# The scan's queues in a deeper software pipeline: one layer of a two-layer network on one core

## The chip, the cores and the metric

The kernel runs on one core of a Trainium2 chip. The metric is the device time of one execution in microseconds (us). TensorE is PE below (PEld is its weight load), VectorE is DVE, ScalarE is ACT, GpSimd is POOL and SyncE is SP.

## The reference, cut to what matters

Eight sequences of 512 tokens with 128 features go through a mixture of experts, a Mamba-2 scan, the same mixture of experts again, and then through a dense feed-forward, an attention and a dense feed-forward (called the tail here). The change is in the scan and in what lies around it.

```python
x = x + 0.5 * moe(layernorm(x))          # 64 experts, 8 per token, at most 128 tokens each
x = x + scan(layernorm(x))               # below
x = x + 0.5 * moe(layernorm(x))
...                                      # dense feed-forward, attention, dense feed-forward

def scan(u):                             # u: (8, 512, 128); 4 heads of 64, state of 128
    z, xBC, dt_raw = split(u @ in_proj_w.T)
    x, B, C = split(silu(conv_b + sum(conv_w[:, k] * shifted(xBC, k) for k in range(4))))
    dt = softplus(dt_raw + dt_bias)
    y = ssd(x, dt, -exp(A_log), B, C) + x * D
    y = y * silu(z)
    y = y * rsqrt(mean(y * y) + EPS) * norm_w
    return y @ out_proj_w.T

def ssd(x, dt, A, B, C):                 # per head, per chunk; a = dt * A, acs = cumsum(a)
    y = ((C @ B.T) * exp(acs_i - acs_j) * dt_j, causal) @ x
    state = state * exp(acs_end) + B.T @ (x * dt * exp(acs_end - acs))
    return y + (C * exp(acs)) @ state_before
```

## The kernel before

A sequence is four tiles of 128 tokens; `x` with all 32 tiles stays on the chip. `moe_layer` gathers the tokens of each expert from a table in memory and adds the results to two tables of sums by indirect DMAs of POOL (L494). `scan_and_route` reads the sums back, adds them to `x`, runs the scan with chunks of 128 tokens, and beside it does the routing for the second mixture (norm, transposition, logits, choice of experts, places), whose results `moe_layer` then uses. `dense_tail` ends the kernel. Each of these is a block: all engines meet at its end. At the end of `moe_layer` POOL waits until the last sums have landed (L497, L498). `clear_semaphores` (L2386) is a block of its own in which POOL clears the semaphores of finished blocks; it stands ahead of the second `moe_layer` and ahead of the tail.

Within `scan_and_route` the order of work is written out by hand, one queue for each engine, each a loop over sequences `b` from -1 to 7. An engine runs its queue strictly in order; semaphores make it wait for what the others hand over. For one sequence the work is this, with the names of the code.

- `join` (DVE, L1343) adds the two loaded tables of sums to `x`; `moments`, POOL's `inverse_root` and ACT's `normalise` make the normed `xn`; PE's `turn` transposes it, ACT keeps it as `xT`.
- `project_steps`, `project_feature`, `project_x`, `project_z` are PE's projections of the sequence; `conv_b` (DVE) and `tap_c`, `add_taps` (ACT, POOL) are the convolutions; `squash_*` apply silu; `turn_x`, `turn_b` transpose.
- `start_time_steps` and `time_steps` (DVE, L1374, 13 small instructions linked one after the other) make `dt` and `a`, with an exponential of ACT in between.
- `rows(b, k)` (PE, L1027) makes the running sums of `a` along the row for tile `k`: four f32 products per tile, 16 per sequence. `add_up` makes them along the column, `keep_sums` (DVE) keeps them. ACT's `exponentials` make `decay` and `reach`; `mask_cb` and `weigh_scores` (DVE) make the scores; POOL's `weigh_x`, `scale_c`, `scale_state` make `xdt`, `xend`, `c_scaled` and `scaled`.
- Tile by tile: `grow` (PE) and `advance` (DVE, L1430) carry the state on; `mix` (PE, L1106) makes `y_up`; `gate` (DVE, L1441) adds the skip (`skipped`) and multiplies with z; `squares` (ACT); `project_out` (PE, L1122) makes the output and the mean square in the one bank `out_up`; `measure` (DVE), `inverse_rms` (POOL) and `finish` (DVE, L1465) bring it into `x`. `project_out(n)` waits until `finish(n - 1)` is done.
- Routing: `route_moments`, `route.inverse_root`, `route.normalise`, `route.turn`, `route.keep` once per sequence; then per step of two sequences (8 tiles) `route.project`, `squash`, `add_bias`, `score_groups`, `rank_groups`, `choose_experts`, `run_ahead`, `count`, `mask`, `invert`, `weigh`, `keep_places`, `split_digits`, `keep_digits`.

PE's results other than `y_up`, `grow_up` and `out_up` go to five banks in turn, in the order that `fill_order` lists (L780). `Fills.claim` lets PE wait until the reader of the bank's previous holder is done:

```python
        if self.previous[key] is not None:
            done, value = self.emptied(*self.previous[key])
            pe.wait_ge(done, value)
```

In the loops the body of `b` holds the late tiles of sequence `b` and the early work of sequence `b + 1`; the last tile's output product of `b - 1` and its routing norm are in it too.

## Time and profile before

| | us |
|---|---|
| median of 3 runs (1210.84 to 1213.71) | 1212.01 |
| the profiled execution | 1210.2 |
| its span, first to last instruction | 1208.5 |
| first routing and loads | 0 to 90 |
| experts, first time | 90 to 312 |
| scan with second routing | 312 to 683 |
| experts, second time | 683 to 910 |
| tail | 910 to 1208.5 |

| engine | busy, us | share of the span |
|---|---|---|
| PE | 780.9 | 65% |
| DVE | 674.5 | 56% |
| ACT | 418.8 | 35% |
| POOL | 707.0 | 59% |

The shares are averages over stages with different limits. What a change in the scan is worth is read from the rows of the scan alone: from the busy time of each engine in a stretch, and from what an engine waits for there. The granted clock is that of PE, as a share of its full clock.

### The profile page before, as it was taken

The page shows a single profiled execution, that of the slowest core. Times are in us where ns is not written, and L with a number is a line of the kernel's source. Part 1 is how long each engine was busy: PE and PEld are TensorE (multiplying, and loading weights), DVE is VectorE, ACT ScalarE, POOL GpSimd, SP SyncE. Part 2 cuts the span into 40 slices and gives each one's busy share as a digit, 9 for nine tenths or more (in the row PEclk, how much of TensorE's full clock was granted, in tenths as well). Part 3 has the DMA queues.
Part 4 walks back from the last instruction along what each step waited for, and adds up shares of the span by engine and source line. Part 5 has one row for each costly group of instructions (what it writes and reads, how often), then busy time and mean ns, then how long its engine had stood idle before and what let it go on. Part 6 is the DMA issues. An engine that isn't in the chain of part 4 may idle for free. (4 is left out here: it accounts for less than half of the span.)

```text
span 1208.5 us, 15283 instructions
## 1 busy us (share of the span) xinstructions
PE 780.9 (65%) x4595; PEld 517.1 (43%) x4614; DVE 674.5 (56%) x2301; ACT 418.8 (35%) x943; POOL 707.0 (59%) x727
## 2 busy tenths in 40 slices
PE   3415556545378888788783256645543789999886
PEld 3304333323156565565573133333222455555545
DVE  5876344422255776768755644443213487777664
ACT  3411111111266666684662011111103444444332
POOL 4435888888144545463743178888872576666550
PEclk9999666766589999899975566776666899999998
DMA  7216555553200000000001134444433000000000
GB/s 238 62 30 165 116 103 99 110 118 63 59 18 1 27 27 4 24 27 9 9 10 30 40 78 82 80 87 79 85 44 88 1 18 27 27 10 10 9 9 18
DMA packets 84385, 64.72 MB, mean 54 GB/s; under 512 B 16976, under 2 KB 81360, under 8 KB 84304
## 3 DMA queue, kind: packets, MB, share of 16 engines
q1 hardware_dynamic: 59440, 42.69, 12.0%
q0 software_dynamic: 24576, 20.99, 11.4%
q8 instruction: 38, 0.62, 0.2%
q14 instruction: 43, 0.35, 0.1%
q10 hardware_dynamic: 288, 0.07, 0.0%
HBM read 38.09 MB, written 25.62 MB: 53 GB/s over the span
## 5 line engine op out<-in xcount | busy, mean ns | idle before, releaser
L494 POOL DMA_INDIRECT sums<-moe_y,moe_rows x128 | 206.1, 1610 | 46.0 <-issue 30.4
L477 POOL DMA_INDIRECT moe_xg<-table,moe_rows x128 | 128.1, 1001 | 61.0 <-issue 32.4
L630 PE MATMUL moe_bank<-ident,moe_xg 128*128 128x128 f32 x128 | 38.2, 394 | 120.6 <-DMA moe_xg<-table,moe_rows 120.6
L576 DVE TENSOR_TENSOR moe_h<-moe_bank,moe_sil 128x128 f32<-128x128 f32 x64 | 18.6, 291 | 168.8 <-ACT moe_sil L736 162.7
L705 ACT ACTIVATE moe_xgT<-moe_bank 128x256 f32<-128x256 f32 x64 | 24.5, 383 | 239.7 <-PE moe_bank L630 239.7
L583 DVE TENSOR_SCALAR moe_y<-moe_bank,moe_xg 128x128 f32<-128x128 f32 x128 | 40.4, 347 | 76.8 <-PE moe_bank L689 64.7
L978 POOL TENSOR_TENSOR ssm_rms<-ssm_ms,minus_half 128x1 f32<-128x1 f32 x32 | 21.8, 682 | 100.0 <-DVE ssm_ms L1462 100.0
L630 PEld LDWEIGHTS moe_bank<-ident,moe_xg 128*128 128x128 f32 x128 | 16.8, 184 | 134.7 <-DMA moe_xg<-table,moe_rows 133.1
L669 PE MATMUL moe_bank<-moe_xgT,moe_w 128*64 128x128 f32 x512 | 59.0, 370 | 22.7 <-ACT moe_xgT L705 22.7
L1866 PE MATMUL tail_sums_up<-tail_vk,upto 128*128 128x512 f32 x128 | 64.6, 629 | 13.7 <-DVE tail_weighted L2167 11.4
L1763 POOL TENSOR_TENSOR tail_vk<-tail_qkv 128x1024 f32<-128x1024 f32 x32 | 62.5, 1952 | 3.3 <-POOL tail_qkv L1746 2.9
L669 PEld LDWEIGHTS moe_bank<-moe_xgT,moe_w 128*64 128x64 f32 x512 | 37.8, 183 | 59.0 <-ACT moe_xgT L705 38.2
L1061 PE MATMUL ssm_fill<-ssm_xT,ssm_tap_w 128*128 128x512 f32 x128 | 59.0, 604 | 0.0
L689 PE MATMUL moe_bank<-moe_w,moe_h 64*128 64x128 f32 x256 | 40.9, 406 | 21.5 <-DVE moe_h L576 21.5
L1746 POOL TENSOR_TENSOR tail_qkv<-tail_qkv,att_qkv_bias 128x384 f32<-128x384 f32 x32 | 32.4, 1013 | 37.7 <-ACT tail_qkv L2004 37.7
L1844 PE MATMUL tail_fill<-tail_down_w,tail_f_h 128*128 128x128 f32 x384 | 48.9, 286 | 8.3 <-DVE tail_f_h L2134 8.2
L2134 DVE SCALAR_TENSOR_TENSOR tail_f_h<-tail_fill,tail_f_sil 128x512 f32<-128x512 f32 (+1 forms) x51 | 33.1, 656 | 36.6 <-ACT tail_f_sil L1998 28.3
L1844 PEld LDWEIGHTS tail_fill<-tail_down_w,tail_f_h 128*128 128x128 f32 x384 | 46.2, 199 | 10.8 <-issue 6.1
L1998 ACT ACTIVATE tail_f_sil<-tail_fill 128x512 f32<-128x512 f32 (+1 forms) x51 | 29.1, 570 | 56.6 <-PE tail_fill L1837 54.9
L188 POOL TENSOR_TENSOR route_ahead<-route_ahead,route_pick 128x64 bf16<-128x64 bf16 x64 | 21.9, 341 | 35.4 <-DVE route_pick L273 31.0
L2185 DVE TENSOR_REDUCE tail_inside<-tail_weighted 128x128 f32<-128x1024 f32 x32 | 39.0, 1218 | 3.9 <-DVE tail_weighted L2167 3.8
L2167 DVE TENSOR_TENSOR tail_weighted<-tail_sums_up,tail_qkv 128x512 f32<-128x512 f32 x64 | 40.9, 680 | 0.0
(283 smaller groups left out, 2214.9 us busy)
## 6 DMA issues: line engine op xcount, KB each, us to landing
moe_w<-in_w SPq DMA_DIRECT2D x64, 192.0 KB, 2.5
sums<-zeros SPq DMA_DIRECT2D x44, 192.0 KB, 2.7
table<-route_xn SPq DMA_DIRECT2D x16, 256.0 KB, 2.4
ssm_part<-sums SPq DMA_DIRECT2D x16, 256.0 KB, 3.5
tail_part<-sums SPq DMA_DIRECT2D x16, 256.0 KB, 3.3
table<-route_score SPq DMA_DIRECT2D x8, 256.0 KB, 2.5
moe_xg<-table,moe_rows POOLq DMA_INDIRECT x128, 2.7
sums<-moe_y,moe_rows POOLq DMA_INDIRECT x128, 3.4
```

The source lines that it names most:

```text
L477: pool.indirect_dma_start(xg[p][k][:, :], None, moe.table[:, :], bass.IndirectOffsetOnAxis(ap=rows[:, e:e + 1], axis=0)).then_inc(gathered ...
L494: pool.indirect_dma_start(moe.sums[k][:, :], bass.IndirectOffsetOnAxis(ap=rows[:, e:e + 1], axis=0), y[r % 2][k][:, :], None, compute_op=A ...
L583: dve.tensor_scalar(y[p][k][:, :], down[k][:, 0:P], xg[r % ring][k][:, P + e:P + e + 1], None, ALU.mult).then_inc(y_ready, 1)
L630: last = pe.transpose(gathered_up[:, k * P:(k + 1) * P], xg[p][k][:, 0:P], c.ident[:, :])
L669: last = pe.matmul(gate_up[k * E:(k + 1) * E, m * CAP:(m + 1) * CAP], w123[p][:, m * P + k * E:m * P + (k + 1) * E], xgT[q][:, k * CAP:(k ...
L689: last = pe.matmul(down[k][:, 0:P], h[q][k * E:(k + 1) * E, :], w123[p][k * E:(k + 1) * E, 2 * P:3 * P], start=True, stop=True)
L1061: last = pe.matmul(up[:, :], tap_w[:, j, m * P:(m + 1) * P], xT[b % 2][:, j:j + SEQ], start=(j == 0), stop=(j == TAPS - 1))
L1763: pool.tensor_tensor(vk[n % 2][:, :, :, :], values, keys, ALU.mult).then_inc(vk_ready, 1)
L1844: last = pe.matmul(up[:, tile(k)], ffn[s].h[:, m, tile(k)], down_w[:, m, :], start=(m == 0), stop=(m == HM - 1))
L1866: pe.matmul(sums_up[m][:, :], c.upto[:, :], sides[:, m * 512:(m + 1) * 512], start=True, stop=True).then_inc(summed, 1)
L2167: dve.tensor_tensor(weighted[:, m * AH // 2:(m + 1) * AH // 2, :, :], sums_up[m][:, :].rearrange("p (h v n) -> p h v n", v=AD, n=AD), quer ...
L2185: dve.tensor_reduce(inside[n % 2][:, :].rearrange("p (h v) -> p h v", v=AD), weighted[:, :, :, :], AX_X, ALU.add).then_inc(inside_ready, 1)
```

## The change

The five queues of `scan_and_route` are written anew. Each loop now runs over 14 or 15 rounds (`b` from -3, -2 or -1 to 11), and a round `b` holds work of up to six sequences: POOL joins `b + 3`, DVE takes the moments of `b + 2`, PE projects `b`, scores and first tiles are those of `b - 1`, late tiles and outputs of `b - 2`, routing of `b - 2` to `b - 4`. `at(b)` leaves out what doesn't exist. Besides:

- `out_up` has two banks, in turn by tile; `project_out(n)` waits for `finish(n - 2)`. The fills have four banks in place of five.
- `join` is POOL's. `weigh_x` and the new `weigh_end` are queued tile by tile. `gate` is split into `skip` and `gate`. The statistics for the routing are taken tile by tile (`measure_tile`).
- In `time_steps` three instructions become `scalar_tensor_tensor` with the same tile as second input; `a_neg` is kept at full width.
- `rows` is left as it is, with 16 f32 products per sequence.
- `STEP_AT` sets the routing steps: three of two sequences, then the last two sequences singly (five steps in place of four); every routing instruction takes `r.many(q)` tiles.
- At the end of `moe_layer` POOL no longer waits for the last sums; SP waits for them ahead of the loads of the scan and of the tail. The blocks that cleared semaphores are gone; POOL clears them at the start of the next block. The experts' output tiles `y` are allocated for the whole program.
- Some waits are added where a buffer's reader is now further away (`keep_x`, `squash_x`, `squash_z`, `mask_cb`, `weigh_end`).

The core of the diff:

```diff
+STEP_AT = {1: 0, 3: 1, 5: 2, 6: 3, 7: 4}
...
-        banks = [bank(f"fill{k}") for k in range(5)]
-        y_up, grow_up, out_up = bank("y_up"), bank("grow_up"), bank("out_up")
+        banks = [bank(f"fill{k}") for k in range(4)]
+        y_up, grow_up, out_up = bank("y_up"), bank("grow_up"), [bank(f"out_up{k}") for k in range(2)]
...
         @block.sync
         def _(sp):
             route = RouteSync(sp, rt)
+            for k in range(CHAINS):
+                sp.wait_ge(before.added[k], E // CHAINS * 16)
...
+            load(6)
+            route.write_rows(0)
+            load(7)
+            route.write_rows(1)
...
             def project_out(n):
+                up = out_up[n % 2]
                 pe.wait_ge(y_ready, n + 1)
-                pe.wait_ge(x_done, n)
+                if n >= 2:
+                    pe.wait_ge(x_done, n - 1)
...
+            for b in range(-1, 12):
+                if at(b):
+                    project_steps(b)
+                if at(b - 2):
+                    rows(b - 2, 3)
+                    grow(b - 2, 1)
+                if at(b - 1):
+                    add_up(b - 1)
+                    turn_b(b - 1)
+                if at(b - 2):
+                    mix(b - 2, 1)
+                if at(b - 1):
+                    rows(b - 1, 0)
+                if at(b - 2):
+                    grow(b - 2, 2)
+                if at(b - 1):
+                    compare(b - 1)
+                    rows(b - 1, 1)
+                if at(b - 2):
+                    mix(b - 2, 2)
+                    project_out(TILES * (b - 2) + 0)
+                    project_out(TILES * (b - 2) + 1)
+                if at(b - 3):
+                    route.turn(b - 3, fills.claim(pe, ("route_xn", b - 3, 0)))
+                if at(b):
+                    project_feature(b, 1)
+                    project_feature(b, 0)
+                if at(b - 1):
+                    rows(b - 1, 2)
+                if at(b - 2):
+                    mix(b - 2, 3)
...
+                if at(b):
+                    project_x(b, 0)
+                if at(b - 1):
+                    grow(b - 1, 0)
+                if at(b):
+                    project_x(b, 1)
+                if at(b - 1):
+                    mix(b - 1, 0)
+                if at(b - 2):
+                    project_out(TILES * (b - 2) + 2)
+                if at(b + 1):
+                    turn(b + 1)
...
             def time_steps(b):
-                link(dve.tensor_scalar(s2[:, :], u[:, :], 2.0, None, ALU.add))
+                link(dve.scalar_tensor_tensor(out=s2[:, :], in0=u[:, :], scalar=2.0, in1=u[:, :], op0=ALU.add, op1=ALU.max))
                 link(dve.reciprocal(s[:, :], s2[:, :]))
-                link(dve.tensor_tensor(s[:, :], s[:, :], u[:, :], ALU.mult))
+                link(dve.scalar_tensor_tensor(out=s[:, :], in0=s[:, :], scalar=1.0, in1=u[:, :], op0=ALU.mult, op1=ALU.mult))
...
-                link(dve.tensor_scalar(q[:, :], s2[:, :], 1.0 / 15.0, None, ALU.mult))
+                link(dve.scalar_tensor_tensor(out=q[:, :], in0=s2[:, :], scalar=1.0 / 15.0, in1=s2[:, :],
+                                              op0=ALU.mult, op1=ALU.min))
...
-            for k in range(CHAINS):
-                pool.wait_ge(added[k], n_pairs * 16)
...
+        pairs = [slice(q * T2, (q + 1) * T2) for q in range(STEPS)]
+        halved = pairs[:-1] + [tiles(SEQS - 2), tiles(SEQS - 1)]
...
-                    clear_semaphores(nc)
```

## Rows read from the trace of the kernel before

**Rows 1.** The page: the chain that ended last, shares of the span by engine.

```profile
PE 14%; DVE 4%; issue 2%; ACT 2%; POOL 1%; DMA 0%; DVEq 0%; POOLq 0%; ACTq 0%; SPq 0%
```

**Rows 2.** Busy by stretch: length, PE, PEld, DVE, ACT, POOL, granted clock, DMA share, GB/s.

```profile
312.00:683.00 371.00, 270.45 (x1589) 193.38 (x1592) 239.65 (x789) 215.35 (x457) 173.07 (x229) 0.84 0.08 21
```

**Rows 3.** The same view: four stretches of the scan.

```profile
415.00:451.00 36.00, 31.02 (x198) 22.00 (x199) 23.46 (x75) 25.87 (x55) 17.85 (x23) 0.95 0.08 23
492.00:572.00 80.00, 64.20 (x391) 45.38 (x391) 58.05 (x195) 53.45 (x114) 43.31 (x56) 0.91 0.05 14
612.00:650.00 38.00, 24.29 (x164) 20.74 (x162) 25.98 (x93) 16.85 (x41) 17.48 (x22) 0.67 0.06 15
650.00:683.00 33.00, 6.38 (x23) 4.48 (x24) 16.39 (x61) 7.62 (x13) 11.83 (x23) 0.50 0.10 25
```

**Rows 4.** Waits of PE, 492 to 572: total us, times, longest us.

```profile
PE ssm_grow_up L1103 <- POOL ssm_xend L957: 5.0, 2, 3.9
...
PE ssm_y_up L1117 <- DVE ssm_skipped L1449: 2.5, 1, 2.5
PE ssm_out_up L1126 <- DVE x L1467: 2.4, 2, 1.2
```

**Rows 5.** Timeline around the block ends: start, us, engine, line, tiles, idle before.

```profile
304.90 1.55 POOL L494 DMA_INDIRECT sums<-moe_y,moe_rows  x1 [0.45 <-issue]
312.31 0.15 POOL L163 MEMSET route_ahead<- 128x64 bf16 x1 [5.85 <-POOLq L376]
...
902.07 1.55 POOL L494 DMA_INDIRECT sums<-moe_y,moe_rows  x1 [0.45 <-issue]
910.42 18.54 SPq L1712 DMA_DIRECT2D tail_part<-sums  x10
```

**Rows 6.** Instructions of a line: duration ns min/median/max, first and last start us.

```profile
L376 POOLq DRAIN  x2: 3636/3644/3652, 308.4 to 905.5; - x2
...
L2399 POOLq EVENT_SEMAPHORE_RANGE_CLEAR  x3: 302/352/764, 682.1 to 909.3; - x3
```

**Rows 7.** Timeline of DVE: the first sequence's masked scores.

```profile
344.26 0.69 DVE L1416 TENSOR_TENSOR ssm_cb<-ssm_fill,upto 128x512 f32<-128x512 f32 x1
```

**Rows 8.** Instructions of a line, as above: joins, and parts of the time steps.

```profile
L1346 DVE TENSOR_TENSOR x<-x,ssm_part x8: 680/681/692, 316.0 to 566.7; 128x512 f32<-128x512 f32 x8
L1741 POOL TENSOR_TENSOR x<-x,tail_part x7: 1253/1272/1274, 919.1 to 1084.7; 128x512 f32<-128x512 f32 x7
...
L1376 DVE TENSOR_SCALAR ssm_s<-ssm_u x8: 164/1234/1239, 331.2 to 595.8; 128x16 f32<-128x16 f32 x8
L1378 DVE TENSOR_TENSOR ssm_s<-ssm_s,ssm_u x8: 174/842/905, 331.7 to 597.3; 128x16 f32<-128x16 f32 x8
L1382 DVE SCALAR_TENSOR_TENSOR ssm_q<-ssm_q,ssm_s x48: 174/176/1183, 332.3 to 600.5; 128x16 f32<-128x16 f32 x48
L1389 DVE TENSOR_TENSOR ssm_a<-ssm_dt,ssm_a_neg x8: 174/174/177, 336.7 to 601.3; 128x16 f32<-128x16 f32 x8
```

**Rows 9.** Timeline from the last `x` of the scan to its end.

```profile
649.18 0.35 DVE L1467 SCALAR_TENSOR_TENSOR x<-ssm_out_up,ssm_rms,x 128x128 f32<-128x128 f32 x1 [0.66 <-POOL ssm_rms L978]
...
656.31 3.65 PE L314 MATMUL ssm_fill<-gate_w,route_xT 128*128 128x64 f32 x16 [0.78 <-ACT route_xT L347]
...
666.32 0.69 DVE L250 TENSOR_TENSOR route_beats<-route_g 128x512 bf16<-128x512 f32 x1
...
670.02 1.11 DVE L264 MAX8 route_top<-route_choice 128x8 f32<-128x64 f32 x8
...
673.88 2.99 POOL L188 TENSOR_TENSOR route_ahead<-route_ahead,route_pick 128x64 bf16<-128x64 bf16 x8 [10.64 <-DVE route_pick L273]
...
680.75 1.15 ACT L367 ACTIVATE route_digit_bf<-route_digit 128x512 bf16<-128x512 int32 x2 [2.10 <-DVE route_digit L293]
```

**Rows 10.** Groups of PE, 415 to 451: busy us, mean ns, idle before.

```profile
L1117 PE MATMUL ssm_y_up<-ssm_score,ssm_xdt 128*64 128x128 f32 x32 | 3.8, 324 | 1.5 <-issue 1.5
...
L1130 PE MATMUL ssm_out_up<-ones,ssm_square 128*128 128x1 f32 x13 | 1.8, 231 | 0.0
```

More of the change, by code:

```diff
@@ L446, in _ @@
             wait_table(sp, rt)
+        stale = released_semaphores(c)
         @block.gpsimd
         def _(pool):
+            for first, end in stale:
+                pool.sem_clear(range(first, end))
             if not routed:
@@ L2281, in start @@
             nc.semaphore("eps_made") as eps_made, nc.Block() as block:
+        c.released |= {made.num, masked.num, eps_made.num}
         @block.sync
@@ L2383, in attention_weights, with new_semaphore, released_semaphores @@
     return wt
-def clear_semaphores(nc):
-    used = sorted(int(n) for n in nc.released_uncleared_semaphores)
-    runs = []
+def new_semaphore(nc, ctx, c, name):
+    made = ctx.enter_context(nc.semaphore(name))
+    ctx.callback(c.released.add, made.num)
+    return made
+def released_semaphores(c):
+    used, runs = sorted(c.released), []
+    c.released.clear()
     for n in used:
@@ L2394, in clear_semaphores @@
             runs.append([n, n + 1])
-    with nc.Block() as block:
-        @block.gpsimd
-        def _(pool):
-            for first, end in runs:
-                pool.sem_clear(range(first, end))
+    return runs
 def finish(nc, x, out, background):
```

726 lines of the change are left out of this document (366 added, 360 removed).

## The prediction

> **What bounds the kernel now.** I read first the chain that ended last: its shares add up to about a quarter of the span and all name the last stage, so it says nothing of the stage that the change rewrites [rows 1]. So I went by stretches. The scan with the second routing takes 371 of 1208.5 us, and in it no engine is near full: PE 270, DVE 240, ACT 215, POOL 173 us busy [rows 2]. Then I cut the scan finer. In the 36 us of one sequence without a routing step (415 to 451) PE is busy 31.0, DVE 23.5, ACT 25.9, POOL 17.9. In the 80 us of two sequences with one routing step (492 to 572) PE is busy 64.2, DVE 58.1, ACT 53.5, POOL 43.3 [rows 3]. PE is the busiest, and what costs time is its idle share: 5 us per sequence there, 7.9 here. The clock granted in these stretches is 0.95 and 0.91, so most of it is spent at the higher of the two levels. The end is worse: 612 to 650 has PE busy 24 of 38 at 0.67, and 650 to 683 has PE busy 6 of 33 and DVE 16, a bare chain. The waits say why: PE stops for `xend`, for `skipped`, for `x` [rows 4]. Each engine runs its queue in order, and a queue holds one sequence's links so close together that each waits for the link before it. The period from the first `a` (336.7) to the eighth (601.3) is 264.6/7 = 37.8 us [rows 8].
>
> **The change, part by part.** The axis below is the profiled execution's; it took 1210.2 us, 1.7 over its span and 1.8 under the median of 1212.0. I take the difference off the median.
>
> Block ends. POOL issues the last scatter at 304.90 for 1.55, yet the scan's first instruction runs at 312.31; for the tail it is 902.07 and 910.42 [rows 5]. In between lie a wait for the landing, a POOL drain of 3.64 and, where semaphores are cleared, a block of its own [rows 6]. The change moves the wait to SP, just ahead of the loads, and the clears into POOL's queue. The drain starts at 308.4 by its row, so 308.4 - 306.45 = 1.9 us lies ahead of it, and I take 1.75 of this. At the tail it is 905.5 - 903.6 = 1.9, plus about 0.9 for the block that cleared (910.42 less 905.5 + 3.64 = 909.1, less some 0.4 of barrier): 2.75. Ahead of the expert stage the same block goes, two clears of 0.30 and 0.35 and an estimated 0.35 of meeting: 1.0. Bounds: if the drain itself holds until the landing, only the clears go, 1.9 in all; if it shrinks, up to 3.6 more at each of two places. Behind SP's new wait are the loads only, which need the sums anyway, and at the scan the table's rows, needed two rounds later. POOL's clears (0.30 to 0.76) stand ahead of its first join, which waits longer than that for the load. SP's queue now has seven loads ahead of the first table row; each waits for a join that POOL makes three rounds ahead, and the last table write is half as large as before and still has the search for rows to land in: nothing for either.
>
> First sequence. Its join goes from DVE (0.68 twice) to POOL (1.27 twice by the tail's rows) [rows 8]: +1.2, on the path once. Later joins stand three sequences ahead and are covered. First `a` at 336.7 - 1.75 + 1.2 = 336.
>
> The time-step chain. Three of its instructions become scalar-tensor forms with two inputs. Today the first, a one-input form, has a shortest of 164 ns and a median of 1234, the third, of two inputs, 174 and 842; the scalar-tensor form has a median of 176 but a longest of 1183 [rows 8]. So no form is safe from being stretched, and I take no gain. Bounds: -1.7 us of DVE per sequence (the stretching of the first and third, 1.07 and 0.67, goes) and +10.5 (the first rival).
> The Trainium skill (SBUF — State Buffer, Who interferes with whom) says that VectorE with two SBUF inputs and GpSimd reading SBUF exclude one another for the whole instruction. By it the rewriting frees nothing and POOL's joins add collisions; the 842 agrees. Going by it changes a chance, not this sum.
>
> The steady period. Work on PE stays: 64.2/2 = 32.1 per sequence. The sums stay 16 products per sequence, at no cost. Of the 15.8 idle in those 80 us, the rows name 5.0 for `xend`, 2.5 for `skipped`, 2.4 for `x` [rows 4]. In the new queues `xend` is made tile by tile, with the first one ahead of POOL's join and most of PE's x projection; `skipped` is split from the gate and stands ahead of other DVE work; two out banks let a product start two tiles before `x` is finished. I walked one period through the queues with the trace's durations: DVE, ACT and POOL reach each handover before PE asks. The tightest that I found are the growths of tiles 1 and 2: the sums, `b_tok`, a mixing and the rows of step sums lie between them on PE, an estimated 4 us, and DVE must add the state in that time (0.4). What is late next is DVE in a sequence with a routing step: 58.1 - 23.5 = 34.6, less 1.4 of join, 33.2. So I put back a third of the old idle, 2.4: a period of 34.5. Bounds: no idle, 32.1; all of it, 40.
>
> Filling. The second `a` needs the first sequence's PE work, which today ends with `cb` at 344.3 [rows 7], then two feature products, the convolution and the time steps, together some 10: 355. The third `a` comes after a round without the late part of a sequence. That part on PE is 10.5 of the 31 (four rows, without the first tile's mixing a little less) [rows 10]; with its sums and growth about 11 goes, so 20 busy, and with waits 27 (bounds 20 and 34.5). Then five periods of 34.5: the eighth `a` at 355 + 27 + 172.5 = 554.5, against 601.3.
>
> Emptying. From the eighth `a`, 0.8 of a period to the next round's start (28), that round without its early part 26, and 10 until `x` is finished: 64, against 649.2 - 601.3 = 47.9 now. So a deeper pipeline gives back 16. The lower bound is 26, DVE's busy time in 612 to 650 [rows 3]. That is 618.5, against 649.2.
>
> Last routing. From the last `x` at 649.18 to the last digits, 680.75 + 1.15, are 32.7 us of chain over 8 tiles; it becomes 4 tiles, the other 4 having gone ahead. Half of the logits' 3.65 goes (1.8), of MAX8's 1.11 and the replacements behind it (1.5), of the eight sums' 2.99 (1.5) [rows 9]; some 0.28 for each of six DVE rows like 666.32, 0.55 for two on POOL, 0.25 for four on ACT (3.8); 1.4 in which DVE splits the earlier digits, and 0.6 of statistics taken tile by tile. Together 10.6; the earlier step's inversion comes in between, +0.7. Left: 22.8. Scan's end at 641.
>
> Sum: 681.9 - 641 = 40.9 less, with the tail's 2.75 and the clears' 1.0, 44.6. 1212.0 - 44.6 = 1167. The formula behind it: end = 441 + 5.8 x period.
>
> **Rivals.** *VectorE takes over.* Its two-input instructions meet POOL, which is busier: 43.3 + 5.1 in two sequences, and over 0.7 of a 34.5 us period. The time steps, weighing and gating are 21 such instructions per sequence; at 0.67 each for three quarters of them DVE gains 10.5, and 33.2 becomes 43.7 in rounds with a routing step, against 34.5 in the others: 39 on the mean. It decides once DVE's gain exceeds the 1.3 us that lie between 33.2 and 34.5. For: the 842. Against: DVE has 12 us to spare in rounds without a step, and what it loses there costs nothing. End 667; 1193.
> *Filling and emptying aren't light.* Latency, not work, sets them: 28, 34.5, 34.5 and 13 in place of 19, 27, 26 and 10. End 669; 1195. For it speaks 650 to 683, where a chain runs with everything idle.
> *Slower: four fill banks.* One bank goes from the fills to the out product, so each claim on PE waits for the reader of the fill four places back, not five. There are 18 claims per sequence. The end stays where it is, and the kernel is slower beyond, from a period of (681.9 + 3.75 - 441)/5.8 = 42.2, that is PE idle of 10.1 or 0.56 us per claim. At a period of 45 it is 1228. Against: no row of today's waits on PE is the claim of a bank.
> The Trainium skill (Perfetto Trace Analysis, Matmuls) advises rotating independent products through PSUM banks so that reading out overlaps the next; cutting the fills' rotation goes against it. No row shows four banks.
> *Better.* PE gapless at 32.1, DVE's stretching gone, the drain shorter: end 620, 7 us at the block ends; 1145.
>
> **Chances.** Forecast 0.48, with its own range 1152 to 1184 (period 33 to 36.5, filling and emptying 5 us either way). VectorE 0.20, heavy ends 0.12, better 0.10, four banks 0.07, and 0.03 that the parts cancel. The range from 1147 to 1199 leaves out the slower case, the cancelling and the better one beyond its edge. A measurement of this kernel tells about 0.2% from no change, 2.4 us. Faster 0.89, same 0.03, slower 0.08.
>
> **What would show it.** Right: `a` every 33 to 36 us in the middle, PE over 0.9 busy there at a granted clock of at least 0.95, the `xend`, `skipped` and `x` waits gone from PE, the last routing chain at about 23 us, the scan's first instruction 1.75 earlier after the last scatter. VectorE's case: time-step rows of 0.8 to 1.2 us and PE waiting for `score` or `y`. Four banks: PE waits on fills, released by ACT's or DVE's reading. The forecast is wrong if the middle's period stays above 37, or if the first three and the last two rounds take as long as full ones.

## The result, and the profile after

The changed kernel takes 1125.72 us (median; 1123.82 to 1126.53), the kernel before beside it 1211.87. The ratio is 0.9285, 95% interval 0.9269 to 0.9302: 86 us less. The forecast was 1167, a gain of 45, with a range from 1147 to 1199. The direction held; the gain is nearly twice the forecast and the time lies below the range. The profiled execution took 1125.82, its span 1124.1.

Busy time by stretch, changed kernel (length, then PE, PEld, DVE, ACT, POOL with their instructions, granted clock, DMA share, GB/s). The first line answers [rows 2], the others [rows 3]: two sequences without a routing step, two sequences with one, one more, the emptying of the pipeline, the last routing.

```profile
312.70:602.00 289.30, 243.29 (x1592) 177.84 (x1596) 242.44 (x796) 210.03 (x460) 195.59 (x248) 0.90 0.10 26
384.00:411.10 27.10, 27.10 (x191) 20.00 (x190) 23.38 (x71) 23.70 (x54) 20.56 (x25) 1.00 0.11 31
411.10:439.70 28.60, 28.60 (x204) 21.50 (x203) 24.67 (x73) 25.59 (x56) 21.76 (x26) 1.00 0.04 10
439.70:501.80 62.10, 58.00 (x400) 42.59 (x401) 58.04 (x191) 51.20 (x113) 46.78 (x59) 1.00 0.06 14
501.80:533.30 31.50, 30.05 (x200) 21.32 (x199) 29.38 (x105) 23.50 (x53) 21.19 (x29) 1.00 0.03 9
533.30:578.50 45.20, 36.44 (x283) 31.07 (x283) 40.46 (x142) 30.31 (x65) 31.25 (x43) 0.81 0.07 19
578.50:600.00 21.50, 4.20 (x16) 2.77 (x16) 15.49 (x71) 5.15 (x12) 8.52 (x16) 0.50 0.13 31
```

Three things are to be seen. PE is busy all of the time in a round without a routing step. In the two rounds from 439.7 to 501.8, of which the first has a step, DVE is busy 58.04 of 62.10 us, and PE as long, 58.00. And PE's busy time for the whole scan is 243.3, where it was 270.5 with as many instructions (1592 and 1589): the instructions stayed, their time did not.

PE's waits of the changed kernel, 439.7 to 533.3 (total us, times, longest). They answer [rows 4]: `xend` and `x` are gone, 1.0 of `skipped` is left, no row exceeds 1.7.

```profile
PE ssm_fill L1109 <- DVE ssm_cb L1474: 1.7, 2, 1.3
PE ssm_fill L341 <- POOL route_ahead L188: 1.6, 1, 1.6
PE ssm_y_up L1173 <- DVE ssm_skipped L1508: 1.0, 1, 1.0
PE ssm_y_up L1173 <- POOL ssm_xdt L998: 1.0, 1, 1.0
PE ssm_grow_up L1159 <- DVE ssm_state L1495: 0.2, 1, 0.2
```

Timeline of the changed kernel around the scan's start and the tail's start (start, us, engine, line, tiles, idle before). It answers [rows 5].

```profile
307.23 1.55 POOL L515 DMA_INDIRECT sums<-expert_y,moe_rows  x1 [0.30 <-issue]
313.05 0.15 POOL L162 MEMSET route_ahead<- 128x64 bf16 x1 [4.27 <-POOLq L393]
...
821.11 1.55 POOL L515 DMA_INDIRECT sums<-expert_y,moe_rows  x1 [0.30 <-issue]
826.61 1.48 SPq L1774 DMA_DIRECT2D tail_part<-sums  x3
```

From the last scatter to the scan are 5.82 us, to the tail 5.50; before, 7.41 and 8.35.

The eight `a` (line 1444 of the changed kernel) start at 338.6, 359.2, 383.8, 411.1, 439.7, 474.1, 501.8 and 533.3. The scan's end on the same timeline: the first product of each of the two rounds behind the eighth `a`, the last `x`, the last digits.

```profile
534.86 1.05 PE L1086 MATMUL ssm_fill<-upto,ssm_a 128*128 128x128 f32 x8
...
552.80 1.14 PE L1086 MATMUL ssm_fill<-upto,ssm_a 128*128 128x128 f32 x8
...
578.29 0.35 DVE L1531 SCALAR_TENSOR_TENSOR x<-ssm_out_up,ssm_rms,x 128x128 f32<-128x128 f32 x1
...
600.93 0.72 ACT L384 ACTIVATE route_digit_bf<-route_digit 128x256 bf16<-128x256 int32 x2 [1.36 <-DVE route_digit L311]
```

The forecast's steps beside this, in us (the experts ahead of the scan ended 2.3 later in this execution, so the first line counts from the scan's first POOL instruction):

| step | forecast | measured | difference |
|---|---|---|---|
| scan's start to the first `a` | 25.4 | 25.5 | 0.1 |
| first to third `a` | 46 | 45.2 | -0.8 |
| five periods, to the eighth `a` | 172.5 | 149.5 | -23.0 |
| emptying, to the last `x` | 64 | 45.0 | -19.0 |
| last routing, to the last digits | 22.8 | 23.4 | 0.6 |

Two steps failed, by 42 us together, and the others held. The experiments ask why.

### The profile page after: what moved, and what is told of

It is laid out like the page before. It is cut to its first block and busy times, and to the rows that moved or that the text cites. A ratio compares the mean times of both kernels' runs of the same rounds, so it can differ in the third digit from the quotient of the medians.

```text
span 1124.1 us, 15523 instructions
## 1 busy us (share of the span) xinstructions
PE 755.7 (67%) x4597; PEld 501.9 (45%) x4616; DVE 675.0 (60%) x2308; ACT 413.5 (37%) x946; POOL 732.0 (65%) x746
## 3 DMA queue, kind: packets, MB, share of 16 engines
q1 hardware_dynamic: 59456, 42.69, 12.8%
## 5 line engine op out<-in xcount | busy, mean ns | idle before, releaser
L515 POOL DMA_INDIRECT sums<-expert_y,moe_rows x128 | 208.5, 1629 | 46.8 <-issue 31.7
L601 DVE TENSOR_SCALAR expert_y<-moe_bank,moe_xg 128x128 f32<-128x128 f32 x128 | 40.5, 347 | 74.0 <-PE moe_bank L707 64.0
L687 PE MATMUL moe_bank<-moe_xgT,moe_w 128*64 128x128 f32 x512 | 59.4, 372 | 22.7 <-ACT moe_xgT L723 22.7
L1116 PE MATMUL ssm_fill<-ssm_xT,ssm_tap_w 128*128 128x512 f32 x128 | 58.4, 600 | 0.0
L707 PEld LDWEIGHTS moe_bank<-moe_w,moe_h 64*128 64x128 f32 x256 | 25.7, 245 | 34.6 <-DVE moe_h L594 31.8
```

Of the source, the lines that this page charges most:

```text
L515: pool.indirect_dma_start(moe.sums[k][:, :], bass.IndirectOffsetOnAxis(ap=rows[:, e:e + 1], axis=0), y[r % 2][k][:, :], None, compute_op=A ...
L687: last = pe.matmul(gate_up[k * E:(k + 1) * E, m * CAP:(m + 1) * CAP], w123[p][:, m * P + k * E:m * P + (k + 1) * E], xgT[q][:, k * CAP:(k ...
L707: last = pe.matmul(down[k][:, 0:P], h[q][k * E:(k + 1) * E, :], w123[p][k * E:(k + 1) * E, 2 * P:3 * P], start=True, stop=True)
L1116: last = pe.matmul(up[:, :], tap_w[:, j, m * P:(m + 1) * P], xT[b % 2][:, j:j + SEQ], start=(j == 0), stop=(j == TAPS - 1))
```

## The experiments

Each run stands beside runs of the kernel before on its chip, and ratios are to these. The changed kernel's is 0.9285; a difference of 0.001 is 1.2 us, and a run's gain or loss in us below is its ratio's difference from 0.9285 in this measure.

### What sets the rounds

Two taps of four:

```diff
-                for j in range(TAPS):
+                for j in (2, 3):
                     last = pe.matmul(up[:, :], tap_w[:, j, m * P:(m + 1) * P], xT[b % 2][:, j:j + SEQ],
-                                     start=(j == 0), stop=(j == TAPS - 1))
+                                     start=(j == 2), stop=(j == 3))
```

> The changed kernel, with two of the four taps of the x convolution left out: 8 of TensorE's 204 records of one sequence, each 0.456 us, so 3.65 us less per sequence and nothing less on any other engine. The output is that of a convolution with two taps. Theory: TensorE sets the rounds without a routing step (27.3 to 28.6 us between two a, no idle), VectorE those with one (34.4 and 31.5). Then the first kind falls until ScalarE or VectorE (23.4 to 23.7 busy) sets it, to some 25.5, the second kind stays; with a little at the end, 12 to 16 us less: about 1112. Rival, a handover sets the rounds and TensorE only looks full: 0 to 3 us less. Rival, the clock: with TensorE idle a tenth of the time the granted clock falls to 0.91 to 0.95, as in the kernel before, the records that are left take longer and half of the gain goes: about 1119.

The same products twice:

```diff
-                for j in range(TAPS):
+                for j in 2 * list(range(TAPS)):
```

> The changed kernel, with the products of the x convolution made twice over into the same bank: TensorE 7.3 us more per sequence, nothing else. Theory: TensorE sets all rounds, its busy time between the first and the eighth a (about 190 of 195 us) grows by 7 x 7.3 = 51, so the time by 45 to 55: about 1176; the rounds come to 35 to 37 us, with and without a routing step alike. Rival, TensorE has room in every round: less than 25 us more.

Less on DVE:

```diff
-                for j in range(TAPS - 2, -1, -1):
+                for j in (0,):
...
-                for n in (13, 11, 9, 7, 5, 3):
+                for n in (5, 3):
```

> The changed kernel, with less work on VectorE: two of the three shifted taps of the B convolution (0.75 us each) and four of the six polynomial terms of the time steps (0.28 each) left out, 2.6 us per sequence. The output is that of the shortened sums. Theory: only rounds in which VectorE is full gain, those with a routing step (34.4 and 31.5 us), and the first a, which waits for this chain; the rounds of 27.3 to 28.6 stay, as TensorE sets them: 6 to 10 us less, about 1118. Rival, VectorE sets all rounds: 2.6 x 8 = 21 less, 1105. Rival, TensorE sets all: only the first a, 2.6 less, 1123.

Measured: two taps 0.9226 (0.9201 to 0.9251), 7 us less where 12 to 16 were expected; twice 0.9645 (0.9616 to 0.9673), 44 more, just under the expected 45; less on DVE 0.9264 (0.9238 to 0.9289), 2.5 less where 6 to 10 were expected, and the interval can't tell it from nothing. Busy time by stretch, two taps: one round without a routing step, then two of which the first has one.

```profile
382.70:408.90 26.20, 24.67 (x184) 18.82 (x183) 23.66 (x73) 23.74 (x56) 20.62 (x25) 1.00 0.11 32
436.30:498.60 62.30, 54.99 (x372) 42.74 (x371) 57.95 (x192) 49.23 (x111) 46.65 (x59) 0.89 0.05 14
```

The same, products twice:

```profile
397.70:431.90 34.20, 34.20 (x206) 23.06 (x205) 23.91 (x72) 23.74 (x54) 20.82 (x25) 1.00 0.08 25
467.40:538.00 70.60, 70.56 (x430) 48.17 (x429) 59.55 (x192) 49.14 (x110) 46.59 (x59) 1.00 0.05 13
```

The same, less on DVE:

```profile
380.60:407.80 27.20, 27.20 (x189) 19.87 (x187) 22.39 (x66) 23.71 (x54) 20.84 (x25) 1.00 0.11 31
436.40:498.20 61.80, 58.97 (x395) 43.48 (x395) 57.03 (x180) 50.76 (x113) 46.71 (x59) 0.97 0.06 14
```

With 7.3 us more on PE a round without a step grows from 27.3 to 34.2, nearly one for one: PE sets it. With 3.65 less it falls by 1.1 only, to 26.2, so the expected 25.5 was too low: PE now stands still for 1.5 us, and in this round and the next (408.9 to 436.3) its waits are 1.7 us for the state that DVE adds and 1.3 ahead of `y_up`. The two rounds from 436.3 to 498.6 give back nothing (62.3 against 62.1): DVE is busy there as before (57.95), while PE stands still more and its clock falls to 0.89. The 7 us are what the clock rival named (about 1119), but its mechanism wasn't seen where the gain was to come from: in the rounds without a step the clock stayed at 1.00. With 2.6 us less on DVE per sequence the rounds without a step don't move (27.2), the two from 436.4 to 498.2 lose 0.3; the first `a` comes 1.2 us sooner after the joining (20.5 in place of 21.7). So PE sets the rounds without a step, as the theory said, but in those with one the room is smaller than it said: to lighten PE or DVE alone gives next to nothing. That fits two engines that bind together, or a chain of handovers through both; no run lightens both, so this stays open.

### Why PE's work shrank

The first trial was on the kernel before: 11 products per sequence that nobody reads, put ahead of its stalls.

```diff
+            def spare(up, many):
+                for _ in range(many):
+                    pe.matmul(up[:, 0:P], c.upto[:, :], c.upto[:, :], start=True, stop=True)
...
                 up = fills.claim(pe, ("steps", b, 0))
+                spare(up, 3)
...
             def grow(b, k):
+                if k == 0:
+                    pe.wait_ge(state_ready, (TILES - 1) * b)
+                    spare(grow_up, 5)
...
             def mix(b, k):
+                if k == 0:
+                    pe.wait_ge(skip_ready, n)
+                    spare(y_up, 3)
```

> The kernel before, with 11 products per sequence that nobody reads (128x128, two constants, into a bank that is overwritten next), put just ahead of TensorE's waits: five before the first growth, three before the first mixing, three before the steps' projection; some 3 us of the 5 to 8 us in which TensorE idles. All else is as before. Theory: part of TensorE's busy time in the kernel before was the price of its stalls. Kept busy, the granted clock between the first and the eighth a rises from 0.90 to 0.97 or more, the kernel's own records there take 8 to 15 us less, and the time goes down or stays, 1200 to 1214, with more work. Rival, the records cost what they cost and the stalls have nothing to do with it: no change of the clock, and the time goes up by what the spare products outlast the waits, 3 to 12 us: 1215 to 1224.

Measured: ratio 0.9998 (0.9979 to 1.0017). First `a` to eighth, the kernel with spare products: all of PE, then the spare products alone (PE, PEld).

```profile
339.50:608.20 268.70, 234.85 (x1473) 172.85 (x1471) 186.68 (x583) 174.97 (x378) 135.52 (x174) 0.93 0.06 17
339.50:608.20 268.70, 21.10 (x154) 19.42 (x154) 0.93 0.06 17
```

The kernel before, same stretch:

```profile
336.70:601.30 264.60, 217.00 (x1319) 152.85 (x1318) 180.44 (x583) 175.19 (x378) 135.55 (x173) 0.93 0.06 17
```

21 us of added work cost no time, and the kernel's own records take 234.9 - 21.1 = 213.8 in place of 217.0. But the clock over the whole stretch did not rise: 0.93 as before (the 0.90 that the expectation starts from counts from the scan's start). By the round it is split. One round without a step: the kernel before, the kernel with spare products, the spare products alone (PE, PEld).

```profile
406.50:442.70 36.20, 30.29 (x190) 21.17 (x190) 23.65 (x75) 24.28 (x56) 18.00 (x23) 0.95 0.08 23
407.70:442.80 35.10, 31.17 (x212) 22.93 (x212) 24.71 (x75) 24.22 (x56) 18.05 (x23) 1.00 0.08 24
407.70:442.80 35.10, 3.02 (x22) 2.77 (x22) 1.00 0.08 24
```

Here the theory holds: the clock rose to 1.00, and the same 190 records of the kernel itself take 31.17 - 3.02 = 28.15 in place of 30.29. From the fourth `a` to the eighth it fails: 165.4 us at a clock of 0.90 in place of 158.6 at 0.92. The spare products didn't cover the other stalls (the waits for `x` are 8.8 us in the kernel before and 8.9 here). So the run as a whole doesn't decide between the two theories.

So I went the other way, and put one stall back into the changed kernel.

```diff
                     route.turn(b - 3, fills.claim(pe, ("route_xn", b - 3, 0)))
+                if at(b - 1):
+                    grow(b - 1, 0)
                 if at(b):
                     project_feature(b, 1)
...
                     project_x(b, 0)
-                if at(b - 1):
-                    grow(b - 1, 0)
                 if at(b):
                     project_x(b, 1)
```

> The changed kernel; in TensorE's queue the first growth of a sequence is moved ahead, from between the two x convolutions to just behind the turning of the routing's rows. There its xend is not yet made: in the round from 411 to 440 it is ready at 428.05, and TensorE comes to it at 424.96, so TensorE stalls some 3.1 us once per round. No work is added. Theory: a stall costs more than its length, because the granted clock falls with it and because the first records behind a stall take longer. Then the clock between the first and the eighth a falls from 1.00 to 0.97 or less, TensorE's busy time there rises from 189 by 6 or more, and the rounds without a routing step grow by 4 to 6 us, the others by 1 to 4: 1150 to 1160. Rival, only the stall: clock 1.00, busy time as it was, 3.1 us in each round without a step and none in the others, since there VectorE is full: some 16 us more, 1140 to 1144.

Measured: 0.9646 (0.9613 to 0.9679), 44 us more, beyond both theories. First `a` to eighth with the early growth, by stretch:

```profile
337.10:567.90 230.80, 201.94 (x1243) 143.00 (x1243) 167.52 (x535) 163.42 (x361) 141.20 (x173) 0.91 0.05 15
```

PE's waits in it:

```profile
PE ssm_grow_up L1159 <- POOL ssm_xend L1007: 28.8, 7, 6.2
```

Its feature products (duration ns min/median/max, first and last start):

```profile
L1109 PE MATMUL ssm_fill<-ssm_xT,ssm_in_w x28: 592/1061/1061, 348.3 to 557.2; 128*128 128x512 f32 x28
```

The changed kernel's answers to the first and the last of these, by stretch:

```profile
338.60:533.30 194.70, 189.14 (x1264) 136.79 (x1264) 172.94 (x535) 163.91 (x364) 141.66 (x175) 1.00 0.06 17
```

And its feature products:

```profile
L1109 PE MATMUL ssm_fill<-ssm_xT,ssm_in_w x28: 590/593/697, 345.6 to 518.3; 128*128 128x512 f32 x28
```

The stretch grew by 36.1 us. Idle time makes 28.9 - 5.6 = 23.3 of it (230.8 less 201.9, against 194.7 less 189.1), the rest, 12.8, is busy time: the same products, at a clock of 0.91 in place of 1.00. The feature products, which come right behind the stall, take 1061 ns in the median where they took 593. The stall itself was longer than expected, 4.1 us in the mean against 3.1, and the emptying lost 9.3 more (54.3 us from the eighth `a` to the last `x`).

Still open was whether the clock or the moved order made the busy time. The next run keeps order and waits and fills the stall:

```diff
             def grow(b, k):
+                if k == 0:
+                    pe.wait_ge(state_ready, (TILES - 1) * b)
+                    spare(grow_up, 13)
```

> The kernel with the early growth, and in each of its stalls 13 products that nobody reads (128x128, constants, some 3.6 us at the higher level, into the growths' bank ahead of the growth). The kernel's own products, their order and what they wait for are those of the early growth, which took 1170.3 with stalls of 28.8 us in the middle, a clock of 0.91 there and TensorE busy for 201.9 us. Theory: the 13 us of busy time beyond the stalls are the clock's, which falls because TensorE stands still. With the stalls filled the clock in the middle comes back to 0.98 or more, TensorE's own records (without the 7 x 3.6 us of spare ones) go back to 187 to 192 us, and the time falls by 8 to 15 though 25 us of work are added: 1155 to 1162. Rival, the busy time comes from the moved order, not from the standing still: the time stays at 1168 to 1173, own records at 200. Rival, spare work costs: above 1174.

Measured: 0.9495 (0.946 to 0.9529), 18 us less than with the empty stall, more than the expected 8 to 15. With the stall filled, first `a` to eighth: all work, then the spare products alone (PE, PEld).

```profile
339.50:555.30 215.80, 207.53 (x1432) 155.66 (x1431) 168.59 (x534) 163.16 (x361) 140.47 (x172) 1.00 0.06 16
339.50:555.30 215.80, 21.75 (x182) 20.87 (x182) 1.00 0.06 16
```

Its feature products:

```profile
L1113 PE MATMUL ssm_fill<-ssm_xT,ssm_in_w x28: 590/592/593, 350.4 to 544.6; 128*128 128x512 f32 x28
```

And PE's waits in that stretch:

```profile
PE ssm_grow_up L1166 <- POOL ssm_xend L1007: 5.3, 5, 1.8
PE ssm_grow_up L1082 <- DVE ssm_state L1502: 2.8, 2, 1.7
```

The clock is back at 1.00, the feature products at 592 ns, PE's own records at 207.5 - 21.8 = 185.8. The stretch is 21.1 us longer than in the changed kernel, and the spare work in it is 21.75. So in the changed kernel the moved order costs nothing in this stretch; the standing still costs its own length and a lower clock behind it. That is shown. The Trainium skill (TensorE: Matmul & The Clock Gate, Part 1: The HAM clock gate) says that the lower of the two levels is the default and that activity of the array lifts it; by that rule products without use can pay, and these two runs agree: a ratio of 0.9646 without them, 0.9495 with them.

That the kernel before paid the same price stands in its own trace. In the 80 us of [rows 3] its clock is at the lower level three times; the first follows a wait of 3.9 us for `xend`.

```profile
498.50:505.40 6.90, 5.57 (x30) 4.80 (x28) 1.55 (x3) 5.81 (x15) 2.84 (x3) 0.51 0.00 0
542.90:546.30 3.40, 3.40 (x10) 1.72 (x11) 2.98 (x15) 1.68 (x5) 2.90 (x3) 0.50 0.00 0
566.80:570.20 3.40, 3.40 (x14) 1.93 (x10) 3.15 (x14) 0.93 (x3) 0.22 (x1) 0.50 0.02 5
```

PE is busy 12.4 us in them. At twice the clock this work would take about half, an estimate by the two levels: 64.2 - 6.2 = 58.0, which is what the changed kernel shows (58.00).

### The parts beside

The kernel before with the block ends alone:

```diff
             route = RouteSync(sp, rt)
+            for k in range(CHAINS):
+                sp.wait_ge(before.added[k], E // CHAINS * 16)
...
-            for k in range(CHAINS):
-                pool.wait_ge(added[k], n_pairs * 16)
```

> The kernel before, with only the ends of the blocks changed: the wait for the last scatter-adds goes from POOL's queue to SP's, ahead of the next stage's loads, and the clearing of semaphores goes into the next block. The scan's queues, banks and routing steps are those of before. The forecast took 1.75 us at the scan, 1.0 ahead of the second experts and 2.75 at the tail: 5.5, ratio 0.9955. Rival, POOL's drain itself holds until the scatter-adds have landed: 1.9, ratio 0.998. Rival, the drain shrinks: up to 9, ratio 0.993.

Measured: 0.996 (0.9943 to 0.9977), 4.8 us less; the forecast's 5.5 lies well inside, the rivals' 1.9 and 9 outside. Timeline of POOL and, at the tail, SP:

```profile
307.71 1.55 POOL L515 DMA_INDIRECT sums<-expert_y,moe_rows  x1 [0.30 <-issue]
313.53 0.15 POOL L162 MEMSET route_ahead<- 128x64 bf16 x1 [4.27 <-POOLq L393]
...
903.55 1.55 POOL L515 DMA_INDIRECT sums<-expert_y,moe_rows  x1 [0.49 <-issue]
909.04 6.27 SPq L1736 DMA_DIRECT2D tail_part<-sums  x6
```

From the last scatter 5.82 us to the scan and 5.49 to the tail, to a hundredth what the changed kernel shows.

The last two sequences as one step again:

```diff
-STEP_AT = {1: 0, 3: 1, 5: 2, 6: 3, 7: 4}
+STEP_AT = {1: 0, 3: 1, 5: 2, 7: 3}
```

> The changed kernel, with the last two sequences routed as one step of eight tiles, as before the change; the queues are as in the changed kernel. The forecast took 9.9 us of gain for the single routing, all of it in the chain from the last x to the last digits. Theory: the chain goes from 23.4 back to some 32 to 33 us and nothing else changes: 8 to 11 us more, 1134 to 1137. Rival: in the last two rounds VectorE is busy 40.5 of 45 us, part of it the seventh sequence's step; without it the last x comes up to 5 us sooner, and only 3 to 6 us are lost, 1129 to 1132.

Measured: 0.9325 (0.9292 to 0.9358), 4.8 us more than the changed kernel; by the two intervals this is uncertain by 4.5. Its timeline, last `x` and last digits:

```profile
577.97 0.35 DVE L1530 SCALAR_TENSOR_TENSOR x<-ssm_out_up,ssm_rms,x 128x128 f32<-128x128 f32 x1
...
607.95 1.15 ACT L384 ACTIVATE route_digit_bf<-route_digit 128x512 bf16<-128x512 int32 x2 [2.10 <-DVE route_digit L311]
```

The last `x` comes as before (577.97 and 578.29), so the rival falls. The chain is 31.1 us against 23.4: the single step is worth 7.7 by the trace, a little under the expected 8 to 11, where the forecast took 9.9.

Three fill banks:

```diff
-        banks = [bank(f"fill{k}") for k in range(4)]
+        banks = [bank(f"fill{k}") for k in range(3)]
```

> The changed kernel with three fill banks in place of four. It tells how near the four are to a limit, which the forecast's slower rival asked. Theory: with four banks nearly no claim makes TensorE wait (0.9 us in a round, and that in rounds with a routing step), but each claim now waits for the reader of the fill three places back; ScalarE and VectorE read a fill 1 to 3 us behind it, and a fill takes 1 to 3.6 us, so some claims wait: 1 to 4 us per round, 8 to 30 us more. Rival, banks have room: 0 to 3 us more. Rival, the claims set the pace: 5 or more per round, over 40 us more.

Measured: 0.9361 (0.9328 to 0.9393), 9 us more. PE's longest waits on claimed banks, first `a` to last `x`, three banks:

```profile
PE ssm_fill L1116 <- DVE ssm_b_conv L1454: 5.6, 2, 2.8
...
PE ssm_fill L1116 <- ACT ssm_c_tap L1277: 2.0, 1, 2.0
```

Claims do wait now, but in few rounds: second to third `a` are 30.0 us in place of 24.6, the next rounds are as before (27.4, 28.6, 34.3), and the emptying takes 47.9 in place of 45.0. So four banks leave some room, and the forecast's slower rival was far off.

Old forms of the time steps, and the joining back on DVE:

```diff
-                link(dve.scalar_tensor_tensor(out=s2[:, :], in0=u[:, :], scalar=2.0, in1=u[:, :], op0=ALU.add, op1=ALU.max))
+                link(dve.tensor_scalar(s2[:, :], u[:, :], 2.0, None, ALU.add))
```

> The changed kernel with the three rewritten instructions of the time-step chain put back to their old forms (one-input, two-input, one-input). The forecast gave the rewriting no gain, with bounds from -1.7 us of VectorE per sequence to +10.5. In the trace of the changed kernel the same places of the chain are long still (1.09, 0.71, 0.70 us in the mean, where their shortest is 0.17), so the length goes with the place, not with the form. Theory: no change that can be told, 1123 to 1129, ratio 0.927 to 0.931. Rival, the new forms help: VectorE sets the rounds with a routing step and the first a, so 1.7 us more in each of four: 1132. Rival, the new forms hurt: as much less, 1119.

```diff
-                if at(b + 3):
-                    join(b + 3)          # POOL
...
+                if at(b + 3):
+                    join(b + 3)          # VectorE, behind moments(b + 2)
```

> The changed kernel with the joining of the sums put back from POOL to VectorE, three sequences ahead as before. VectorE gets 1.4 us more per sequence, POOL 2.5 less. Theory: VectorE sets the rounds with a routing step, so these grow by 1.4 each, two rounds of the middle and what of it lies at the start; the others, set by TensorE, stay: 2 to 5 us more, less 1.2 at the first a, where VectorE joins faster: 1126 to 1130. Rival, POOL's joins stretch VectorE's two-input instructions beside them: without them VectorE gains more than 1.4 per sequence, and the time falls by 3 to 8: 1118 to 1123.

Measured: old forms 0.928 (0.9257 to 0.9303), joining on DVE 0.9285 (0.9262 to 0.9309): neither makes a difference. In the trace with the old forms the rewritten instruction is as long as with the new one (1249 ns at most, 1030 and 1032 in the median); the last section shows why. With the joins DVE has nine instructions more between the first and the eighth `a` (544, not 535) and yet is busy for 171.7 us, not 172.9. So the rival's stretching is there, and away from POOL's joins DVE gets back as much as they cost it: moving them to POOL gained DVE nothing.

### Warm ends

If standing still costs clock, work without use at the ends should pay.

```diff
+            spare(y_up, 24)
             pe.wait_ge(prepared, 2)
```

> The changed kernel with 24 products that nobody reads (128x128, constants, into the mixing's bank) at the head of TensorE's queue in the scan, where TensorE idles for 23 us before the first rows are turned at 324.4. All else is as in the changed kernel, whose clock is at the lower level from 291.5 to 332.5. Theory: the first products of the scan run at the lower level because TensorE stood still before them; after the spare ones they run at the higher one, and the turning, the steps and the two feature products take 0.5, 0.9 and 1.9 us less, all ahead of the first a: 2.5 to 3.5 us less, 1122 to 1123. Rival, the first a hangs on VectorE's and ScalarE's chain alone: 0 to 1 less. Rival, the spare products come in the way of the first rows: up to 3 more.

```diff
+                if b == 9:
+                    spare(fills.claim(pe, ("spare", 0, 0)), 10)
                 if at(b - 2):
                     grow(b - 2, 2)
...
+                if b == 10:
+                    spare(fills.claim(pe, ("spare", 1, 0)), 18)
...
+                if b >= 10:
+                    spare(fills.claim(pe, ("spare", b - 8, 0)), 8 + 18 * (b - 10))
```

> The changed kernel with the 24 spare products at the start of the scan and further ones in TensorE's waits of the last two rounds and the last routing: 10 ahead of the last growth (a wait of 4.1 us), 18 ahead of the last turning (5.6), 8 and 26 ahead of the two last counts (3.3 and 7.8). In the changed kernel the clock is at the lower level from 568 to 626, 24 us into the experts. Theory: with TensorE kept busy the clock stays up there, the last two rounds lose 1 to 3 us, the first products of the experts (1.8, 1.2, 1.9, 0.6, 1.9, 0.6 us, about half each, one after the other with VectorE between) 2 to 4: with the start 6 to 10 us less, 1116 to 1120. Rival, these ends hang on chains in which TensorE's share is small: no more than the warm start alone, 1122. Rival, spare products delay what waits behind them: 1124 to 1130.

```diff
-            spare(y_up, 24)
+            spare(y_up, 36)
```

> The changed kernel with 36 spare products at the head of the scan instead of the 24 of the warm start. With 24 TensorE stood still for another 3.8 us ahead of the first rows; the clock had come up at 314.7 and was down again from 321.5 to 328.3, just when the first sequence's products ran. Theory: 36 reach to within 0.5 us of the first rows, the clock stays up, and the turning, the steps and the features before the first a take 2.5 to 3.5 us less than in the changed kernel: ratio 0.925 to 0.927, 1121 to 1123. Rival, the chain through ScalarE and VectorE hides it: no change against the warm start with 24, 1124. Rival, the spare ones come in the way: above 1126.

Measured: 24 at the start 0.9268 (0.9243 to 0.9293); with the end too 0.9294 (0.9272 to 0.9316); 36 at the start 0.9266 (0.9239 to 0.9293). Each interval overlaps the changed kernel's (0.9269 to 0.9302), so none is shown to beat it, and the expected 6 to 10 us of the warm ends are not there. Steps and features of the first sequence with 36 spare products:

```profile
325.76 1.08 PE L1106 MATMUL ssm_fill<-ssm_zdt_w,ssm_xT 128*128 128x4 f32 x8 [0.69 <-ACT ssm_xT L1275]
326.70 3.63 PE L1113 MATMUL ssm_fill<-ssm_xT,ssm_in_w 128*128 128x512 f32 x4
```

The steps' products took 1.86 in the changed kernel and take 1.08; the feature products stay at the lower level (3.63 against 3.76): the clock fell once more, from 326.7 to 330.1, behind two short waits of 1.5 and 0.7 us. From the joining to the first `a` are 20.5 us in place of 21.7. At the scan's end the spare products kept the higher level in parts only: from the eighth `a` to the last `x` the clock is 0.82 and the time 45.0 us, as in the changed kernel (0.81, 45.0), and the last routing takes 22.1 in place of 23.4.

## Why the prediction was wrong

**What bounds.** Right: PE was the busiest, its idle share could be won, of the three waits named two are gone and 1.0 us of `skipped` is left, and what is late next is DVE in rounds with a routing step. The mark of PE over 0.9 busy at a granted clock of at least 0.95 was met, with 0.96 busy at 1.00; the mark of an `a` every 33 to 36 us was not, and the periods are 27 to 34.

**The step that failed: "Work on PE stays: 64.2/2 = 32.1 per sequence."** The instructions stayed, their time did not: the time at the lower clock was counted as work. PE's 31.02 and 64.20 [rows 3] were measured at a granted clock of 0.95 and 0.91. Multiplied, they are 29.5 and 58.4; the changed kernel at 1.00 shows 28.6 and 58.0. The two clock figures stood in the same rows, and the text read them as "most of it is spent at the higher of the two levels" and went on with the busy time as a floor. The lower bound of the period, 32.1, was therefore no bound: four of the five periods lie below it (27.3, 28.6, 27.7 and 31.5, beside 34.4), and the mean is 29.9. PE's busy time there is 27.1 + 28.6 + 58.0 + 30.05 = 143.75, 28.75 per period. So of the 23 us, 5 x (32.1 - 28.75) = 16.8 are work that shrank, and 5 x (2.4 - 1.15) = 6.2 idle time that was smaller than "a third of the old". The early growth and its filled stall show that stalls bring such busy time and that filling them takes it away; the trace of the kernel before shows where it lay there.

**The second: the emptying.** The forecast was 28 + 26 + 10: "0.8 of a period to the next round's start", then the two rounds. Measured are 1.6 (533.26 to 534.86), 17.9 (to 552.80) and 25.5 (to 578.29). The eighth `a` comes at the very end of its round on PE, not at its beginning; so the first leg was 26 us too long, and the last, which holds the bare chain of the seventh and eighth sequence's ends, 15 too short. The middle leg was shorter by 8: PE is busy 22.35 of 22.7 us there (533.3 to 556.0), at full clock, so it is bare work. The idea that the deeper pipeline loses 16 us at its end was wrong: from the eighth `a` to the last `x` it took 47.9 before and takes 45.0. The clock is 0.81 in this stretch. PE is busy for 12.2 us of it at the lower level, so by the two levels an estimated 6 us at most hang on the clock; how much of that is on the path was not isolated, as the spare products there didn't hold the clock up.

**What held.** The block ends: 1.6 at the scan (5.82 against 7.41), 1.0 ahead of the experts (last digits to their first instruction 0.26 against 1.23), 2.85 at the tail, 5.4 in all against 5.5; the run with them alone gives 4.8. The first `a`, to 0.1. The filling: 20.6 + 24.6 against 19 + 27, so two misses that cancel, and in its sum luck. The last routing: 23.4 against 22.8, in part luck too: the single step gained 7.7, not 9.9, and the new queues the other 1.6, as the chain of eight tiles in them is 31.1 and not 32.7. No gain from the rewritten time steps: the old forms measure the same. The 1.4 us that DVE was to win by giving up the joins did not come, and cost the sum nothing.

**The rivals.** *VectorE takes over* is half true: the stretched rows are there and DVE is nearly full in rounds with a step, but such a round and the next came to 62.1, not 78. *Filling and emptying aren't light* fell, *four fill banks* too (with three it is only 9 us slower). *Better* was the nearest, and still 19 us too slow, because its period was the same 32.1: no case on the list let PE's work shrink.

## What to carry to other kernels

Busy time of PE in a stretch with stalls is not a floor: read it with the granted clock of the same row, and take the product of the two as an estimate of what is left once the stalls are gone. It came within 1 us in the two stretches here (29.5 and 58.4 against 28.6 and 58.0). A stall on PE that returns in each round can cost more than its length, here 28.8 us of stalls cost 36 in the stretch alone, so a change that closes them can give more than the idle time that the profile names. And where two engines are nearly full, lightening one may give little: in eight sequences, 2.6 us each from DVE gave 2.5 us that can't be told from nothing, and 3.65 each from PE gave 7.

## What the runs showed of the hardware

Short DVE instructions of 16 elements that begin while an instruction of POOL runs end with it, in three of the forms used here. DVE's time steps in the changed kernel, POOL in the same time, and the reciprocal of the same chain:

```profile
434.31 1.19 DVE L1433 TENSOR_TENSOR ssm_s<-ssm_s 128x16 f32<-128x16 f32 x1
...
434.20 1.26 POOL L1016 TENSOR_TENSOR ssm_c_scaled<-ssm_reach,ssm_cT 128x512 f32<-128x512 f32 x1
...
L1431 DVE RECIPROCAL ssm_s<-ssm_s x8: 252/253/254, 335.1 to 530.4; 128x16 f32<-128x16 f32 x8
```

The first ends at 435.50, POOL's at 435.46. With the old, one-input form (`tensor_scalar`) the first instruction of the chain is as long as with the new one. The reciprocal, of one input, is never stretched: at 496.19 it takes 0.25 us within an instruction of POOL from 496.09 to 497.36. The Trainium skill (SBUF — State Buffer, Who interferes with whom) has VectorE with two SBUF inputs, and some forms with one, contend with a GpSimd instruction that reads SBUF, the later of the two being blocked for the whole instruction of the other; these rows agree. The stretching is not free: in the run with the joins on DVE it made up for all the work that the joins are.

The drain at the end of a block is not to be read by its length. With the landing awaited ahead of it POOL's drain took 3.64 [rows 6]; without, the changed kernel's two took longer:

```profile
L393 POOLq DRAIN  x2: 5551/6022/6493, 306.0 to 820.8; - x2
```

But these begin ahead of the last scatter, at 306.0 and 820.8. The last scatters end at 308.78 and 822.66, and the drains some 3.7 us behind them, so as long as with the sums already landed. A drain that holds on until the landing, which was the forecast's lower bound, is not seen. Of the 1.9 us for which POOL no longer waits its first instruction in the scan gains 1.6, since its clear of semaphores (0.33) now stands ahead of it. What takes the 3.6 us is open; the drains of POOL in the blocks that cleared semaphores took 0.04.
